# First blocks of a Mamba prefix scan: when weights are rounded, who makes their low parts, and when rotations run

### Which function is being tuned?

```python
x = L0_attn_u                                   # (1, 2048, 512)
x = x + attn(layernorm(x))                      # a Mamba-2 layer
x = x + ffn(layernorm(x))

# attn, up to the scan
zxbcdt = u @ in_proj_w.T                        # z 1024, xBC 1024 + 2*128, dt 64
conv = depthwise_conv4(xBC)                     # causal, 4 taps
xBC = silu(conv + conv_b)
x, B, C = split(xBC)
dt = softplus(dt_raw + dt_bias)
y = chunked_scan(x, dt, -exp(A_log), B, C) + x * D

# ffn: Walsh-Hadamard transforms around the two products
x = fwht(silu(gate(x)) * up(x) * SU_dp) / SCALE
x = x @ W_down.T * (Wscale_dp * SCALE)
```

### What was edited?

The loads: the second input tile goes behind weight 4 instead of 3, the constants behind all weights but C's, and the third input tile ahead of w_down's chunks. ScalarE rounds weights 0 to 3 first and then one weight after each evacuation of block 0. GpSimd makes the low parts of weights 0 to 4 and 10, VectorE those of 5 to 9. Block 0's raw tiles have places of their own and blocks 1 and 2 a ring of seven, so heads and tails of block 0 need no copies one by one. The normalization of all blocks but the first is applied by ScalarE (scale and shift), not VectorE. The decay sums of block 0 run after the second projection of block 1. The transposes of the next block come after projections 6 to 9 in block 0, 5 to 8 in block 1. VectorE's order in blocks 0 and 1 is written out: all convolutions of block 0 come after the low parts for block 1; the Hadamard tile is made after block 1. The eight rotations move from blocks 1 and 2 to blocks 2 and 3.

```diff
 AFTER_DT, AFTER_SUM = 2, 8
+SUM_AT = {0: (1, 1), **{b: (b, AFTER_SUM) for b in range(1, NBK)}}
+NEXT_AT = [{6: 0, 7: 1, 8: 2, 9: 3}, {5: 0, 6: 1, 7: 2, 8: 3}] + [{2: 0, 4: 1, 6: 2, 8: 3}] * (NBK - 2)
+ROWS_AT = [{}, {6: 0, 8: 1}] + [{2 * s + 2: s for s in range(SUB[b - 1])} for b in range(2, NBK + 1)]
+POOL_LOW = 5
+RAW0 = 7
+MORE = 3
...
-ROT_SLOTS = {slot: n for n, slot in enumerate([(1, i) for i in (1, 3, 5, 7, 9)] + [(2, i) for i in (1, 5, 9)])}
+ROT_SLOTS = {slot: n for n, slot in enumerate([(2, i) for i in (1, 3, 5, 7, 9)] + [(3, i) for i in (1, 3, 5)])}
...
-                if n == 3:
-                    sp.dma_start(later[:], a["c_later"]).then_inc(consts_in, 16)
-                    sp.dma_start(mask[:], a["c_mask"]).then_inc(consts_in, 16)
-                    sp.dma_start(had32[:], a["c_had"]).then_inc(consts_in, 16)
+                if n == 4:
                     load_u(1)
+            sp.dma_start(mask[:], a["c_mask"]).then_inc(consts_in, 16)
+            sp.dma_start(later[:], a["c_later"]).then_inc(consts_in, 16)
+            sp.dma_start(had32[:], a["c_had"]).then_inc(consts_in, 16)
...
             root(0)
-            low_weights(0)
-            low_weights(1)
-            low_weights(2)
+            for n in range(POOL_LOW):
+                low_weights(n)
+            root(1)
+            first_tails()
             for i in range(2):
-                head(0, i)
-            root(1)
-            for b in range(NBK + 1):
+                head(1, i)
+            root(2)
+            for b in range(1, NBK + 1):
...
+                if b == 0:
+                    high_weights(4)
                 for i in range(1, len(TILES[b]) + 1):
...
                     evacuate(b, i - 1)
-                    if i == 1 and b:
+                    if b == 0 and i + 4 < NM:
+                        high_weights(i + 4)
+                    if b == 0 and i == 3:
+                        apply(1)
+                    if b == 0 and i == 6 or b == 1 and i == 5 or b >= 2 and i == 3:
+                        exp_dt(b)
+                    if b == 1 and i == 3:
+                        apply(2)
+                    if b == 1 and i == 4:
+                        silu(0, C_B, SPLIT)
+                    if i == (5 if b == 1 else 1) and b:
                         silu(b - 1, SPLIT + 1, NR - 1)
...
             norm(0)
-            apply(0)
+            apply_first()
...
+            norm(1)
+            low_weights(5)
+            low_weights(6)
+            take_dt(0)
+            low_weights(7)
+            low_weights(8)
+            start_dt(0)
+            low_weights(9)
+            low_part(1, 0)
             dve.wait_ge(consts_in, 3 * 16)
             dve.wait_ge(zeroed, N_ZERO)
-            norm(1)
-            apply(1)
...
+            finish_dt(0)
+            for k in range(1, KD):
+                low_part(1, k)
+            conv(0, 0)
+            conv(0, 1)
+            norm(2)
+            conv(0, 2)
+            conv(0, 3)
+            conv(0, 4)
+            weights_to_end(0)
+            take_dt(1)
+            conv(1, 0)
+            start_dt(1)
+            low_part(2, 0)
+            low_part(2, 1)
+            weigh(0, 0)
+            low_part(2, 2)
+            finish_dt(1)
+            conv(1, 1)
+            weigh(0, 1)
+            low_part(2, 3)
+            conv(1, 2)
+            conv(1, 3)
+            norm(3)
+            conv(1, 4)
+            weights_to_end(1)
+            make_tile_had()
+            for b in range(2, NBK):
+                add_state(b - 2)
                 take_dt(b)
```

More of the change, by code:

```diff
@@ L208, in scan_phase, with slot, before, raw @@
         xw = [xw_mem[:, i * DI:(i + 1) * DI] for i in range(2)]
+        FIRST = HALO + SIZES[0]
+        first_raw = [y[:].rearrange("p t c -> p (t c)")[:, 0:RAW0 * FIRST].rearrange("p (n t) -> p n t", t=FIRST),
+                     xw_mem[:, 0:(len(TILES[0]) - RAW0) * FIRST].rearrange("p (n t) -> p n t", t=FIRST)]
+        more_ring = y[:].rearrange("p t c -> p (t c)")[:, 0:MORE * (HALO + TB)].rearrange("p (n t) -> p n t", t=HALO + TB)
+        def slot(ci):
+            return (ci - CI0[1]) % (NSL + MORE) if ci < CI0[3] else (ci - CI0[3]) % NSL
+        def before(ci):
+            return next((c for c in range(ci - 1, CI0[1] - 1, -1) if slot(c) == slot(ci)), None if slot(ci) < NSL else RAW0 - 1)
+        def raw(ci):
+            if ci < CI0[1]:
+                return first_raw[0][:, ci, :] if ci < RAW0 else first_raw[1][:, ci - RAW0, :]
+            n = slot(ci)
+            return ring[:, n, :] if n < NSL else more_ring[:, n - NSL, :]
         b_rows = [sb(f"b_rows{i}", [P, NS]) for i in range(2)]
@@ L296, in scan_phase @@
         block = ctx.enter_context(nc.Block())
-        N_ZERO = 5
+        N_ZERO = 6
         SETUP = 6 * 16
+        bank_users = []
+        for ub in range(NBK + 1):
+            for ui in range(len(TILES[ub]) + 1):
+                bank_users.append(("tile", ub, ui))
+                if ub < NBK and ui == AFTER_DT:
+                    bank_users.append(("dt", ub, 0))
+                bank_users += [("sum", sb_, 0) for sb_ in range(NBK) if SUM_AT[sb_] == (ub, ui)]
+        place = {user: g for g, user in enumerate(bank_users)}
         def turn(b, n):
-            return PI0[b] + 2 * b + n + ((n > AFTER_DT) + (n > AFTER_SUM) if b < NBK else 0)
+            return place["tile", b, n]
         def bank(b, n):
@@ L322, in chunks, with heads_to, tails_to, wait_low @@
             return ap.rearrange("p (j t) -> p j t", t=Q)
+        def heads_to(ci):
+            return ci - CI0[1] + 1
+        def tails_to(ci):
+            return (1 if ci < RAW0 else 2) if ci < CI0[1] else 2 + ci - CI0[1] + 1
+        def wait_low(engine, n):
+            if POOL_LOW <= n < W_C:
+                engine.wait_ge(w_lo_dve, n - POOL_LOW + 1)
+            else:
+                engine.wait_ge(w_lo_pool, min(n, POOL_LOW) + 1)
         O_SHARE = [3, 3, 2, 0]
@@ L384, in _ @@
             load_z(0)
+            sp.wait_ge(conv_done, CI0[3])
+            sp.wait_ge(tail_done, tails_to(CI0[3] - 1))
             load_z(1)
@@ L463, in tail, with first_tails @@
                 pool.wait_ge(tap_done, ci + 1)
-                nc.gpsimd.tensor_copy(halo[1 - b % 2][:, t, :], raw[:, ci % NSL, ALL[b]:ALL[b] + HALO]).then_inc(tail_done, 1)
+                nc.gpsimd.tensor_copy(halo[1 - b % 2][:, t, :], raw(ci)[:, ALL[b]:ALL[b] + HALO]).then_inc(tail_done, 1)
+            def first_tails():
+                for part, (lo, hi) in enumerate(((0, RAW0), (RAW0, len(TILES[0])))):
+                    pool.wait_ge(tap_done, hi)
+                    nc.gpsimd.tensor_copy(halo[1][:, TILES[0][lo]:TILES[0][hi - 1] + 1, :],
+                                          first_raw[part][:, :, SIZES[0]:SIZES[0] + HALO]).then_inc(tail_done, 1)
             def own_decays():
@@ L505, in _ @@
                         head(b + 1, i + 2 - len(TILES[b]))
-                    if i == 7 and b + 2 <= NBK:
+                    if i == 6 and b + 2 <= NBK:
                         root(b + 2)
-                    if b and i == 3:
+                    if b >= 2 and i == 3:
                         pool.wait_ge(added, b - 1)
@@ L514, in _ @@
                                                 ALU.mult).then_inc(decayed, 1)
-                    if b == 1 and i < 2:
-                        if i == 0:
+                    if b == 1 and 4 <= i < 6:
+                        if i == 4:
                             pool.dma_start(expand[:], a["c_expand"]).then_inc(setup, 16)
@@ L606, in evacuate @@
                 act.wait_ge(proj_ps, PI0[b] + i + 2)
-                if ci >= NSL:
-                    act.wait_ge(conv_done, ci - NSL + 1)
-                    act.wait_ge(tail_done, ci - NSL + 1)
+                if ci >= CI0[1] and before(ci) is not None:
+                    act.wait_ge(conv_done, before(ci) + 1)
+                    act.wait_ge(tail_done, tails_to(before(ci)))
                 if b == 1 and i == 0:
-                    act.wait_ge(w_lo_done, NM - 1)
+                    wait_low(act, POOL_LOW - 1)
+                    wait_low(act, W_C - 1)
                 if b >= 2 and i == 0:
@@ L641, in _, with apply, take_sums, exp_dt @@
             SPLIT = C_B + 5
-            for n in range(2):
-                high_weights(n)
+            def apply(b):
+                act.wait_ge(rs_ready, b + 1)
+                for i in range(ALL[b] // P):
+                    v = un[b % 2][:, i, :]
+                    nc.scalar.activation(v, v, ACT.Identity, scale=rs[:, i:i + 1], bias=shift[:, i:i + 1]).then_inc(xn_done, 1)
+            def take_sums(b):
+                act.wait_ge(suf_ps, b + 1)
+                if b >= 2:
+                    act.wait_ge(xw_done, SI0[b - 1])
+                if b >= 3:
+                    act.wait_ge(decayed, b - 2)
+                nc.scalar.activation(ew[b % 2][:, 0:SUB[b] + 1, :].rearrange("p s h -> p (s h)"),
```

(143 more changed lines are left out.)

77 lines of the change are left out of this document (37 added, 40 removed).

### What does the profiler show before the change?

The page is one execution under the profiler, slowest core; times in us unless marked ns, Lnnn a source line. Parts: engine busy times, 40 slices in busy tenths (PEclk is TensorE's granted clock), DMA queues, the critical chain, the costliest instruction groups (busy, mean ns, idle before and its releaser), DMA issues. The chain is left out here.

```text
span 393.7 us, 5887 instructions; the slowest of 8 cores (384.8 to 393.7 us)
## 1 busy us (share of the span) xinstructions
PE 338.1 (86%) x2060; PEld 275.8 (70%) x2060; DVE 271.6 (69%) x461; ACT 198.9 (51%) x368; POOL 151.1 (38%) x203
## 2 busy tenths in 40 slices
PE   1468799999999999999769697966598699999994
PEld 1458677777777677788548694645473699999993
DVE  2468986899799967996996335999746445344324
ACT  2455465459533664367435467323345475566531
POOL 3256253213231213133646345762103067555640
PEclk9959899999999999998988699867599898999999
DMA  6990331050000370007000160000299536554201
GB/s 188 321 303 37 107 73 14 0 161 0 1 2 0 107 215 0 2 0 109 0 0 1 28 216 8 7 0 2 52 304 383 195 103 220 161 163 130 57 0 53
DMA packets 21444, 36.65 MB, mean 93 GB/s; under 512 B 4648, under 2 KB 6440, under 8 KB 20904
## 3 DMA queue, kind: packets, MB, share of 16 engines
q1 hardware_dynamic: 19016, 34.42, 27.8%
q0 software_dynamic: 2400, 1.87, 3.0%
HBM read 32.67 MB, written 4.92 MB: 95 GB/s over the span
## 5 line engine op out<-in xcount | busy, mean ns | idle before, releaser
L1060 PE MATMUL pj<-xt_hi,w_hi 128*128 128x256 f32 (+4 forms) x240 | 93.2, 388 | 15.0 <-ACT dt_heads L657 6.9
L1062 PE MATMUL pj<-xt_hi,w_lo 128*128 128x256 f32 (+4 forms) x240 | 84.5, 352 | 0.0
L1061 PE MATMUL pj<-xt_lo,w_hi 128*128 128x256 f32 (+4 forms) x240 | 84.3, 351 | 0.0
L1060 PEld LDWEIGHTS pj<-xt_hi,w_hi 128*128 128x128 f32 (+1 forms) x240 | 48.5, 202 | 24.3 <-issue 14.3
L619 ACT ACTIVATE raw<-pj 128x512 f32<-128x512 f32 (+1 forms) x46 | 23.5, 510 | 64.4 <-PE pj L1062 64.1
L1061 PEld LDWEIGHTS pj<-xt_lo,w_hi 128*128 128x128 f32 (+1 forms) x240 | 48.6, 203 | 8.3 <-issue 3.7
L1062 PEld LDWEIGHTS pj<-xt_hi,w_lo 128*128 128x128 f32 (+1 forms) x240 | 48.2, 201 | 5.8
L831 DVE SCALAR_TENSOR_TENSOR even_blocks<-raw,scan_vectors,even_blocks 128x256 f32<-128x256 f32 (+1 forms) x84 | 47.0, 623 | 0.2
L464 POOL COPY halo<-raw 128x3 f32<-128x3 f32 x46 | 14.0, 306 | 68.4 <-ACT odd_blocks L620 41.7
L831 DVE SCALAR_TENSOR_TENSOR odd_blocks<-raw,scan_vectors,odd_blocks 128x512 f32<-128x512 f32 x54 | 38.4, 774 | 0.1
L1653 PE MATMUL gu_ps<-xt_hi,gu_w_hi 128*128 128x256 f32 x128 | 36.7, 287 | 0.9 <-DVE xt_lo L1570 0.9
(11 more groups left out here) (232 smaller groups left out, 747.7 us busy)
## 6 DMA issues: line engine op xcount, KB each, us to landing
gu_w_raw<-in_w_gate SPq DMA_DIRECT2D x16, 256.0 KB, 3.8
gu_w_raw<-in_w_up SPq DMA_DIRECT2D x16, 256.0 KB, 4.0
dn_w_raw<-rotated_dram SPq DMA_DIRECT2D x16, 256.0 KB, 2.7
u_tiles<-in_u SPq DMA_DIRECT2D x3, 1024.0 KB, 10.7
odd_blocks<-in_w_in SPq DMA_DIRECT2D x10, 256.0 KB, 11.3
odd_blocks<-in_w_out SPq DMA_DIRECT2D x2, 1024.0 KB, 8.2
odd_blocks<-in_w_down SPq DMA_DIRECT2D x8, 256.0 KB, 7.9
rotated_dram<-odd_blocks SPq DMA_DIRECT2D x8, 256.0 KB, 2.9
```

What stands on the lines that cost most here:

```text
L1060: nc.tensor.matmul(dst, w_hi[:, n, k, 0:m], hi[:, k], start=(k == 0), stop=False)
L1061: nc.tensor.matmul(dst, w_hi[:, n, k, 0:m], lo[:, k], start=False, stop=False)
L1062: ins = nc.tensor.matmul(dst, w_lo[:, n, k, 0:m], hi[:, k], start=False, stop=(k == KD - 1))
```

### What were the times without the change?

| | us |
|---|---|
| time, median of 3 runs | 394.14 (393.69 to 394.27) |
| span of the profiled execution, core 4 | 393.7 |
| spans of the 8 cores | 384.8 to 393.7 |
| TensorE busy in the span | 338.1 (86%) |
| VectorE busy | 271.6 (69%) |
| ScalarE busy | 198.9 (51%) |
| GpSimd busy | 151.1 (38%) |
| TensorE's longest wait before a projection: behind the first dt copy of ScalarE | 6.9 |

### What was expected?

VectorE was taken to set the pace from block 1, holding the first rotation until 90 to 96 us; plus 5.1 for rotations, less 93, 2 to 8 us lost. Forecast 398.5 us, between 388 and 404.

### Faster or slower?

Change in run time: +6.4%.

| | before | after |
|---|---|---|
| time, median (us) | 394.01 (393.69 to 394.27, 4 runs) | 417.92 (416.57 to 422.06, 4 runs) |
| ratio | | 1.0641, 95% interval 1.0565 to 1.0718 |
| slowest core of the profiled execution | 393.7 | 417.4 |
| spans of the 8 cores | 384.8 to 393.7 | 406.2 to 417.4 |

The change makes the kernel 24 us slower.

A forecast was written before the change was run, and what follows sets the result against it.

The forecast's parts named there:

- The lead in block 0: Block 0: projections follow the weight loads, so block 1 begins near 37 us instead of 46; about ten microseconds won.
- VectorE was to set the pace after that: After 37 us VectorE owes some 52 us of convolutions, norms and other work, and only then makes the Hadamard tile.
- The first rotation of block 2 was to wait for the tile: After block 2's second tile: rotation can't start before about 90 us, nearer 96 with waits; TensorE was there at about 93.
- The prediction's balance: At block 2's first rotation: 90 to 96, plus 5.1 for rotations, less 93, gives 2 to 8 us lost.
- the five rotations still ahead: Five rotations of 1.03 us each, done by then before, now lie where TensorE is full; 5.1 us charged.
- clock loss: A stall of TensorE lowers the clock for some microseconds; about as much comes back in the last blocks.
- that credit: Last blocks: less norm work on VectorE gives back about as much as the lowered clock costs.
- The 1.3 us that the prediction gave the tile: VectorE's making of the Hadamard tile, after its put-off work: 1.3 us and two short operations.

### Why the prediction missed: the direction came true, the size and one path did not

The prediction said 398.5 us, between 388 and 404, with 0.62 for slower. It is slower, by 24 us and not by 4.5. In what follows the dt copy of a block is ScalarE's copy of that block's dt projection out of its PSUM bank, and the Hadamard tile is what the rotations of w_down multiply by.

*The lead in block 0 is real, but smaller.* It was estimated that block 1 would begin at 37 us instead of 46. Its first matmul came at 39.5 us instead of 46.2, and the dt copy of block 1 at 44.1 instead of 50.0. From 12 to 37 us, while the weights arrive and are split, TensorE makes 137 matmuls instead of 110. Which of the edits to block 0 does it was not separated.

*VectorE was to set the pace after that, with 52 us of work and some 6 us of waits, and be done with the Hadamard tile at 90 to 96 us.* The work was about as estimated: 47.8 us between the first matmul of block 1 and the end of the tile. The waits were mis-sized: VectorE was idle for 16 us there, 8.6 of them for an exponential and 6.3 for input parts rounded by ScalarE, and the tile was ready at 103.3 us. The exponential had its input at 54.0 us and ran at 66.1, because it stood in ScalarE's queue behind evacuations, a normalization and a silu between two table loads of 1.28 us. The amount of work put off was not what counted here: with 7 us of block 0's convolutions left out the stretch between the dt copies of blocks 1 and 2 took 65.1 us instead of 65.8.

*The first rotation of block 2 was to wait for the tile, and nothing else was charged at that place. This is the step that failed most.* The rotation did wait, 5.4 us. But ScalarE's path was put at nothing, and it was the later of the two. Normalization had been VectorE's, so only VectorE's later work hung on it. Now it stands in ScalarE's queue ahead of a silu and of the dt copy of block 2, and the statistics it needs are taken by VectorE near the end of its put-off work, at 97.2 us. ScalarE waited 10.9 us, and the copy came at 109.9 us instead of 92.7. TensorE, which needed the bank of that projection, waited 5.0 us behind the rotation. With the tile made early and nothing else changed, the wait for the tile was gone, the wait for the copy grew from 5.0 to 11.7 us, and the stretches between the dt copies stayed as they were. So the late tile, the one thing that the prediction let hold TensorE there, cost nothing while the copy came later still; that the direction came true is in part luck.

*The prediction's balance with the measured numbers.* The first rotation of block 2 began at 103.4 us instead of 93.1, 10.3 us late and not up to 3; the five rotations still ahead are 5.1 us, as charged; the wait for the dt copy adds 5.0. That makes 20.4. The lower clock behind the waits adds about 3 (an estimate: the rotation took 2.08 us instead of 1.02, and the projection after it 5.1 instead of 3.3). The sum of some 23 is close to the 23.7 us between the spans of the two profiled cores. The prediction had set the clock loss off against less norm work on VectorE in the last blocks; that credit did not show: behind the dt copy of block 3 the profiled core took 257.1 us, and 256.3 before.

*Rotations put off cost their length where TensorE is full.* Moved alone in the kernel before they changed nothing (ratio 0.9994, 0.9966 to 1.0022): as much was gained in block 1 as was given back. That the changed kernel had no such gain in block 1, where TensorE was waiting anyway, is argued from this and was not measured.

**The main cause.** The changed kernel is slower mostly because jobs stand in the wrong order in in-order queues: ScalarE holds the dt copy of block 2 behind a normalization whose statistics come late, and the exponential of block 1 behind jobs that could wait. Three moves of order show it. In the changed kernel 64.6 to 65.8 us pass between the dt copies of blocks 1 and 2, over the eight cores, and 49.8 to 51.0 between those of blocks 2 and 3; in the kernel before it is 42.7 to 43.5 and 44.7. Taking the statistics for block 3 early, in the place of VectorE's idle time, made the first stretch 53.2 to 54.7 us, but the second 52.1 to 54.6, as TensorE then waited for the Hadamard tile. Making the tile early on top of that made the second 48.4 to 48.6. Running the exponential of block 1 after the third instead of the fifth evacuation, which also saves two table loads, made the first 48.1 to 50.0. Timed on one chip, these three kernels took 406.1, 401.1 (one execution each) and 397.6 us, where the kernel before took 391.2; the changed kernel, on another chip, took 417.9 against 394.0. The ratio to the kernel before falls from 1.064 to 1.015.

**What stays open.** With all three moves the kernel is still slower than before, by a ratio of 1.015 (1.009 to 1.021), though the lead of block 0 is kept. On the profiled core 49.7 us pass between the dt copies of blocks 1 and 2, while the kernel before, with only its rotations moved out of block 1, takes 38.9. In this stretch TensorE still waits 2.5 us for the inputs of the decay sums and VectorE 5.0 us for rounded input. But VectorE is also busy for 43.6 us there and TensorE for 44.2, against 34.5 and 38.9 in the kernel before with its rotations moved out. So more work stands in this stretch than fits in 38.9 us, and part of what is left may be the put-off work after all. Whether the put-off convolutions count once the queues are in order was not tried.

### What carries over to other kernels?

When a job moves to another engine, its input's time moves with it: look at what stands behind it in the new queue, and whether the job's input is ready at that place. A lead in one stage is worth only what the first cross-engine wait behind it lets through; list for each in-order queue the job whose input comes last before counting busy times. Where two waits stand one behind the other at one place, taking away the one that ends first shows nothing (the stretches between the dt copies did not change), and taking away the other shows only part of its worth, since the first is still there (TensorE then waited 4.6 us for the tile). Try them together before calling either harmless.

### What was not expected of the hardware?

Short operations of VectorE with two inputs in SBUF took several times as long when they began during a subtraction of GpSimd. In the kernel before, on the profiled core, the 128x128 product that makes the Hadamard tile took 1.29 us, from 24.57 us on, beside this subtraction of GpSimd:

```profile
24.44 1.28 POOL L443 TENSOR_TENSOR w_lo<-odd_blocks,w_hi 128x512 fp32r<-128x512 f32 x1
```

On the other seven cores of that execution, and on all eight after the change, no subtraction ran beside it and it took 0.29 to 0.30 us. On five of these seven cores the subtraction met the small operation ahead of the product instead, which took 1.10 to 1.30 us there and 0.17 us on the profiled core. On core 0:

```profile
22.66 1.27 POOL L443 TENSOR_TENSOR w_lo<-odd_blocks,w_hi 128x512 fp32r<-128x512 f32 x1
22.86 1.10 DVE L914 TENSOR_TENSOR signed_low<-same_low,had 128x8 f32<-128x8 f32 x1
```

Each time VectorE's operation ended within 0.2 us of the subtraction's end. The low parts of the input (L816), which have one input in PSUM, took 0.69 us beside a subtraction as without. These are readings of traces; no run isolates it. The Trainium skill, GPSIMD Engine Reference, section "Specifications", states that GpSimd's interfaces to SBUF are shared with VectorE and that they contend when a VectorE instruction has two SBUF inputs. The stretched operations have two; that agrees. The 1.3 us that the prediction gave the tile came from such a stretched record.
